# Decoder kernel: first weight loads on ScalarE's queue, and GpSimd work reordered at the end of two attention stages

**Profile.** How to read it: one execution, slowest core, us unless ns; L and a number is a source line. 1 busy time by engine, 2 the same in 40 slices (tenths; PEclk the granted TensorE clock), 3 DMA queues, 4 the chain that set the end, 5 groups by cost and what they waited for, 6 DMA issues and landing times.

```text
span 479.2 us, 8595 instructions; the slowest of 8 cores (476.4 to 479.2 us)
## 1 busy us (share of the span) xinstructions
PE 460.5 (96%) x3022; PEld 387.4 (81%) x3022; DVE 254.4 (53%) x578; ACT 289.6 (60%) x815; POOL 302.1 (63%) x288
## 2 busy tenths in 40 slices
PE   6999999999999999799999999999899999999985
PEld 5878557777777767599999999898779999999963
DVE  2687562655554586724555445454544455455544
ACT  4699616566555762434986767767713676666821
POOL 2186663665666844481998788787840486696941
PEclk9899999999999999999999999999999999999999
DMA  7997329526334353000098423324330376520000
GB/s 167 328 308 257 107 83 332 201 103 247 115 152 172 101 200 144 1 0 2 3 298 317 176 90 137 127 96 169 135 129 1 124 258 217 193 89 2 1 0 22
DMA packets 12249, 67.14 MB, mean 140 GB/s; under 512 B 2224, under 2 KB 2736, under 8 KB 4656
## 3 DMA queue, kind: packets, MB, share of 16 engines
q1 hardware_dynamic: 12208, 66.60, 40.5%
HBM read 66.34 MB, written 0.26 MB: 139 GB/s over the span
## 4 chain that ended last, share of the span: by engine, by line
PE 78%; POOL 7%; DVE 5%; ACT 4%; issue 3%; DMA 2%; SPq 0%; POOLq 0%; ACTq 0%; DVEq 0%
PE bank L55 47%; PE bank L2080 5%; POOL w_low L180 3%; PE bank L982 3%; PE bank L974 3%; PE bank L2102 2%; DMA w_raw<-in_a_wq 2%; PE bank L1017 2%; PE bank L309 1%; PE bank L315 1%; PE bank L310 1%; PE bank L1790 1%; ACT a_pb L567 1%; POOL x_pb L1934 1%; PE bank L737 1%
## 5 line engine op out<-in xcount | busy, mean ns | idle before, releaser
L180 POOL TENSOR_TENSOR w_low<-w_raw,w_high 128x512 fp32r<-128x512 f32 x158 | 202.1, 1300 | 57.9 <-ACT w_high L166 55.3
L166 ACT ACTIVATE w_high<-w_raw 128x512 fp32r<-128x512 f32 x148 | 84.7, 631 | 3.2 <-DMA w_raw<-in_a_wq 3.2
L55 PE MATMUL bank<-xT_high,w_high 128*128 128x256 f32 (+1 forms) x176 | 51.3, 291 | 2.9 <-DVE w_low L183 2.8
L55 PE MATMUL bank<-xT_low,w_high 128*128 128x256 f32 (+1 forms) x176 | 50.7, 288 | 0.0
L55 PE MATMUL bank<-xT_high,w_low 128*128 128x256 f32 (+1 forms) x176 | 50.6, 288 | 0.0
L1626 POOL TENSOR_TENSOR a_pb<-a_pb,a_rinv 128x512 f32<-128x512 f32 (+1 forms) x32 | 25.8, 827 | 29.1 <-DVE a_rinv L1744 29.1
L55 PEld LDWEIGHTS bank<-xT_high,w_high 128*128 128x128 f32 x176 | 33.8, 192 | 3.6 <-DVE w_low L183 3.0
L1678 ACT ACTIVATE a_pb<-bank,a_nmax 128x256 f32<-128x256 f32 x64 | 26.3, 416 | 13.5 <-DVE a_nmax L1736 12.2
L55 PEld LDWEIGHTS bank<-xT_high,w_low 128*128 128x128 f32 x176 | 33.9, 192 | 0.0
L55 PEld LDWEIGHTS bank<-xT_low,w_high 128*128 128x128 f32 x176 | 33.8, 192 | 0.1
L2080 PE MATMUL bank<-x_xT,w_raw 128*128 128x128 f32 x256 | 31.0, 275 | 0.0
(11 more groups left out here) (303 smaller groups left out, 1282.1 us busy)
## 6 DMA issues: line engine op xcount, KB each, us to landing
w_raw<-in_x_wq SPq DMA_DIRECT2D x16, 1024.0 KB, 5.0
w_raw<-in_x_wo SPq DMA_DIRECT2D x16, 1024.0 KB, 5.8
w_raw<-in_a_wo SPq DMA_DIRECT2D x9, 1024.0 KB, 8.1
w_raw<-in_a_wq SPq DMA_DIRECT2D x8, 1024.0 KB, 6.2
w_raw<-in_x_wk SPq DMA_DIRECT2D x3, 1024.0 KB, 17.7
w_raw<-in_x_wv SPq DMA_DIRECT2D x3, 1024.0 KB, 13.0
w_raw<-in_f_w SPq DMA_DIRECT2D x2, 1024.0 KB, 5.7
w_raw<-in_a_wk SPq DMA_DIRECT2D x1, 1024.0 KB, 4.7
```

Of the source, the lines that this page charges most:

```text
L55: last = nc.tensor.matmul(out, lhsT, rhs, start=start and i == 0, stop=stop and i == len(passes) - 1, skip_group_check=cover)
L166: self.nc.scalar.activation(self.high[:, slot, c], raw, ACT.Copy).then_inc(self.m.high_act, 1)
L180: self.nc.gpsimd.tensor_tensor(self.low[:, slot, c], raw, f32(self.high[:, slot, c]), ALU.subtract).then_inc(self.m.low_pool, 1)
```

**Timings so far.**

| what | value |
|---|---|
| time, median of 3 runs (lowest to highest) | 482.15 us (481.14 to 482.52) |
| the profiled execution's own time | 481.14 us |
| its span, slowest core (all cores) | 479.2 us (476.4 to 479.2) |
| busy share PE / DVE / ACT / POOL | 96% / 53% / 60% / 63% |
| chain that ended last: PE / POOL / DVE / ACT / issue / DMA | 78% / 7% / 5% / 4% / 3% / 2% |
| chunk 0 of the query weights: issue begins, rounding of it begins | 2.12 us, 10.03 us |
| x, 256 KB each half: issue to landing, median | 3.9 us |
| query weights, 256 KB each chunk: issue to landing, median | 8.0 us |

**Computes.**

```python
# layer 0 self-attention: 32 heads of 16, one key/value head, causal
q = x @ wq_w.T + wq_b;  k = x @ wk_w.T + wk_b;  v = x @ wv_w.T + wv_b
weights = softmax(where(causal, q @ k.T / sqrt(16), -inf))
x = layernorm(x + (weights @ v) @ wo_w.T + wo_b)
...
# layer 1 cross-attention: 32 heads of 128, 4 key/value heads, 256 tokens + 64 of context
probs = softmax((x @ Wq) @ (concat([x, ctx]) @ Wk).T / sqrt(128))
x = layernorm(x + (probs @ (concat([x, ctx]) @ Wv)) @ Wo)
# layer 1 mixture
x = layernorm(x + mixture(x))
```

**Change tried.** Both 256 KB loads of query chunks 0 and 1 move from SyncE's queue to the head of ScalarE's program, ahead of its first wait; the semaphores are the same. In the last head group of layer 0 self-attention GpSimd adds the bias before the split of the previous outputs, and spreads the last reciprocals before the last two chunks are split. In layer 1 cross-attention the two last normalisations come before low parts that stood ahead of them; step 14 makes two low parts behind its normalisation, and step 15 makes the last four behind its own.

```diff
@@ Stream.load
             if b == 0:
-                sp.dma_start(self.raw[:, 0, 1:2], src[:, 1:2]).then_inc(self.second, 16)
                 sp.dma_start(self.raw[:, 0, 2:], src[:, 2:]).then_inc(self.arrived[0], 16)
...
-    def load_first(self, sp):
-        sp.dma_start(self.raw[:, 0, 0:1], self.batches[0][1][:, 0:1]).then_inc(self.first, 16)
+    def load_first(self, act):
+        for i, arrived in enumerate((self.first, self.second)):
+            act.dma_start(self.raw[:, 0, i:i + 1], self.batches[0][1][:, i:i + 1]).then_inc(arrived, 16)
@@ l0_self_attention
             sp.dma_start(xraw[:, kts], a["xT"][:, kts]).then_inc(arrived, 16)
-        w.load_first(sp)
         sp.dma_start(k.first[:], a["first"]).then_inc(m.cst, 16)
...
         for c in range(NCH):
+            last = c == NCH - 1
             spread(c, 0)
             split(3 * c)
+            if last:
+                pool.wait_ge(m.cst2, 32)
+                nc.gpsimd.tensor_tensor(k.acc[:], k.acc[:], bo_b[:].unsqueeze(1).to_broadcast([P, NT, D]),
+                                        ALU.add).then_inc(m.bias_done, 1)
             if c:
                 outputs_split(c - 1, 1)
-            split(3 * c + 1)
+            if not last:
+                split(3 * c + 1)
             spread(c, 1)
-            if c < NCH - 1:
+            if not last:
                 outputs_split(c, 0)
                 split(3 * c + 2)
-        pool.wait_ge(m.cst2, 32)
-        nc.gpsimd.tensor_tensor(k.acc[:], k.acc[:], bo_b[:].unsqueeze(1).to_broadcast([P, NT, D]),
-                                ALU.add).then_inc(m.bias_done, 1)
+        split(len(beside) - 2)
         split(len(beside) - 1)
...
     def scalar(act):
+        w.load_first(act)
         act.wait_ge(m.kv_in, 16)
@@ l1_cross_attention
         for p in range(STEPS):
 
-            w.split_low(pool, *final[2 * p + max(0, p - SPREAD)])
+            if p < STEPS - 2:
+                w.split_low(pool, *final[2 * p + max(0, p - SPREAD)])
             pool.wait_ge(m.inv_done, p + 1)
             nc.gpsimd.tensor_tensor(pb[:, p % 2], pb[:, p % 2], rinv[:, p % 2].unsqueeze(2).to_broadcast([P, 2, KEYS]),
                                     ALU.mult).then_inc(m.p_done, 1)
-            w.split_low(pool, *ahead(p))
+            w.split_low(pool, *(final[2 * STEPS - 1] if p == STEPS - 2 else ahead(p)))
```

**Outcome.** Slower: a run takes 0.51% more time than it did.

The changed kernel took 484.27 us (median of 9 runs, 482.85 the fastest), against 482.35 us for the kernel before, measured beside it (median of 9 runs, 481.07 the fastest). The ratio is 1.0051, with a 95% interval of 1.0028 to 1.0073: about 2.5 us, or half a per cent, slower. Forecast was 3.6 us faster. Executions of 517 us and more, two of each kernel, are left out of the ratio.

What follows compares the result with a forecast made beforehand. The prediction took TensorE, 96% busy, to bound the kernel, so only stretches in which it waits could pay. Its terms, 1.8 + 0.7 + 1.1 = 3.6 us faster, gave 478.5 us, range 476.0 to 481.0.

Steps and rivals of the forecast that it cites:

- the start: Start of the kernel: query chunk 0 ready 1.4 us earlier plus 0.4 us from faster query matmuls, 1.8 us gain.
- with the same time to landing: Start: chunk 0's load, issued near 0.74 instead of 2.12 us, takes equally long to land, moving all up 1.4 us.
- slack: Start: x's second half, there at 6.16 us, can come later without harm, though sharing the engines with 512 KB of weights.
- the strongest way to end slower: Start: the two chunks hold up x, products start about 3 us later, time 483.4 us; chance of slower 0.03.
- The clock: Start, first twelve query matmuls (2.78 us against 1.66 for the next twelve): a shorter gap before them gives back 0.4 us.
- the delay is carried through: Rest of the first stage: no wait for a DMA shows, so the start's 1.8 us gain should be carried through it.
- the end of layer 0 self-attention: There the bias add fits into GpSimd's idle time; TensorE gets back 0.45 and 0.25 us, 0.7 us gain.
- the end of layer 1 cross-attention: There GpSimd takes up step 15's reciprocals at about 455.24 instead of 456.32 us; step 14 gains nothing; 1.1 us gain.

**Why the prediction was wrong.**

**The main cause.** The kernel became slower because the two 256 KB weight loads, issued first of all, delayed x. x's two halves took 8.9 us from issue to landing on the slowest core (core 3), where they had taken 3.2 (3.9 on core 2, the slowest before). x's rounding began at 8.30 us instead of 5.41 (mean of the cores), and TensorE's first product on x at 9.80 instead of 7.00. The first score maxima came 2.98 us later. About half of that is the wait for x, and half is TensorE's clock, which was lower behind that wait. With the loads moved alone the kernel took 485.5 against 482.3 us (ratio 1.0087); with the loads put back and the reorderings kept it took 480.7 against 482.3 (ratio 0.9975).

**The step that failed: the start, counted as 1.8 us of gain, cost 3.0.** The forecast moved the landing of the first query chunk up by 1.4 us, as its issue moved up, "with the same time to landing", and let x have "slack". The first held roughly (6.9 us after, 8.0 and 6.1 on two cores before), the second did not. TensorE needs x first, for the key and value products, and it needs x's low part for the query product, too. x had no slack: in the kernel before, TensorE already stood idle for x on five of the eight cores, for 0.57 to 2.35 us in front of its first product. The slowest core, on which the forecast was read, was not one of them; x came there at 4.59 and 6.16 us. The gain was read there, too: that core waited 2.79 us for the query chunk, while the mean wait of the eight cores for query weights at this place was 1.26 us, so that even with x on time the 1.4 us were not there to win in the mean. Rounding of query chunk 0 did not even come earlier: it began at 10.27 us instead of 8.73, since ScalarE rounds x ahead of it. This was the mechanism named in the forecast as the strongest way to end slower, priced with 3 us and given a chance of 3%; the 3 us were right, the chance was not. Nothing in the profile showed that two loads on another queue could start earlier at no cost to x, and 256 KB loads that took 3.9 us in one place of the line and 8.0 in the next were a warning.

The Trainium skill says it in "DMA: Bandwidth & Descriptors", section "Issuing engines are not separate DMA queues": transfers started by different engines run on the same 16 DMA engines and interleave, and a second issuing engine only saves the time to issue. The measurements agree: x went from 3.9 to 8.9 us to landing (slowest core of each) with the chunks on ScalarE's queue, and with the chunks ahead of x on SyncE's own queue it was 9.1. What the second queue saved is issue time: x went out at 1.17 us with it and at 2.10 with the chunks ahead of it in one queue.

**The clock, counted as 0.4 us of gain, cost about 1.5 of these 3.0.** The forecast took the slow query products of the profiled core (2.78 us for twelve) for the rule and hoped to get some of it back. But seven of the eight cores had a granted clock of 1.00 between 6 and 20 us, and the twelfth query product began 1.3 to 1.4 us behind the first; on the profiled one it was 0.88 and 2.4 us. There was little to win and much to lose: with x late, all eight fell to 0.76 or 0.88. On the profiled core TensorE had run out of idle products (they compute nothing that is used and only keep it busy) and stood still for 3.74 us until x came. Its granted clock was 1.00 up to 9 us and 0.50, which is the lower of its two levels, 1.2 GHz, from 11 to 16 us; the key and value products, the four idle products between them and much of the first queries ran at that. With 14 more idle products at the head of the program the clock went back to 1.00 on seven cores, and the stretch from the first product on x to the first maxima shrank from 9.56 to 8.03 us. TensorE has next to no idle time in that stretch in either kernel (0.00 and 0.07 us in the mean), so the 1.5 us are slower products and nothing else.

**Right: the delay is carried through.** It was forecast as a gain that no DMA wait would absorb. The sign was wrong, but the carrying was not: with the loads moved alone, 3.07 us at the first maxima were 3.24 at the last norm but one, 447 us later.

**Right: the end of layer 0 self-attention, 0.7 us.** VectorE waited 2.95 us for the bias, but TensorE only 0.45 and 0.25 us. Measured, the stretch from the first maxima to the first norm went from 50.59 us to 50.01 in the changed kernel and to 49.76 with the loads put back, so 0.6 to 0.8 us. The bias add (2.37 us) now runs in GpSimd's idle time, and TensorE has no idle time before that product or before the next transposes.

**Nearly right: the end of layer 1 cross-attention, 1.1 us.** The last normalisation now starts 0.07 us behind its reciprocals instead of 1.15, so the cause was read rightly. The stretch up to the norm is 0.89 us shorter, the same on all kernels with this part. Between the two last normalisations it is 1.07 us less (3.88 against 4.95). The other 0.2 us met TensorE's own work: on core 3 the last normalisation ended at 459.53, and TensorE was at the residual (line 72) and took the transposes of the probabilities up at 459.81, 0.28 us later. The timeline shows it (start us, us, engine, line, work):

```profile
458.95 1.02 PE L72 MATMUL bank<-own,first 128*128 128x512 f32 x2
459.81 0.84 PE L2107 MATMUL bank<-first,x_pb 128*128 128x128 f32 x6
```

Before, it was waiting and took them up 0.06 us after the end of the normalisation. On the eight cores it was 0.05 to 0.07 us before and 0.26 to 0.31 after.

**The sum.** 3.0 lost at the start, 0.6 and 0.9 won at the ends, leave 1.4 to 1.5 us of loss in the mean of the cores, and the slowest core of the profiled executions was 2.2 us later (481.4 against 479.2); the timed ratio says 2.5 (1.4 to 3.5). The mean of the cores lies at the lower edge of that; what sets the slowest core apart from the mean is not shown.

**Not foreseen.** That a transfer that is issued later on the second queue also loses was not in the forecast: with the two chunks issued near 3 us on ScalarE's queue, x was on time (5.40 us), but the second rounding of query weights began at 15.05 us instead of 10.79, and the kernel took 486.6 us against 482.3. The megabyte loads on SyncE's queue, which had always been issued behind the chunks in one line, now ran beside them.

**What to carry to other kernels.**

When several loads are needed at once at the start, ask which one the first instruction of the critical engine waits for, and price every load that is issued ahead of it or beside it as a delay of it, not always in proportion to its bytes (one 256 KB load cost x 2.4 us, two cost 2.9). Issuing on a second queue reordered the loads here: it brought the chunks in sooner and x later. The order within one queue also protected: the small urgent loads that had stood ahead of megabyte batches lost that when they were issued beside them on a queue of their own (second rounding at 15.05 us instead of 10.79). And read the start on all cores, not only on the slowest: a gap or a low clock there may be that core's alone.

Moving a piece of work off an engine's busy end into its idle time could be priced well here, because the price was taken from the idle time of the engine that bounds the stage (0.7 us) and not from that of the engine that waited (2.95 us).

**What the runs showed of the hardware.**

- The transfers at the start show how unevenly DMA time is shared. On ScalarE's queue two 256 KB loads that were issued near 3 us needed 12.9 us (median of the two, on the slowest core) beside megabyte loads on SyncE's queue, while 512 KB on SyncE's queue needed 7.7 us at the same time.
- One 256 KB load issued beside x put x's first half back by 2.4 us, and two by 2.9 to 3.7 us in three executions (means of the eight cores).
- A delay of 3 us that was made in the first 20 us of a 480 us kernel was still there in full at the last norm but one. Half of it was not waiting but TensorE's clock: with the same loads and more idle products ahead, the work behind the wait took 8.03 us instead of 9.56.
- Cores with the same program and the same load order had x's first half between 3.84 and 6.48 us, and chunk 0 between 7.16 and 10.03 us, in one execution (the kernel before).
